# A decoder layer's cross attention moved from stacked bf16 operands in DRAM to fp32 operands in SBUF, 32 partitions per head, worked through in chunks of 512 tokens

**Profile.** How to read it: one execution, slowest core, us unless ns; L and a number is a source line. 1 busy time by engine, 2 the same in 40 slices (tenths; PEclk the granted TensorE clock), 3 DMA queues, 4 the chain that set the end, 5 groups by cost and what they waited for, 6 DMA issues and landing times.

```text
span 864.7 us, 12776 instructions
## 1 busy us (share of the span) xinstructions
PE 732.6 (85%) x3738; PEld 388.3 (45%) x3771; DVE 481.1 (56%) x1000; ACT 297.4 (34%) x462; POOL 181.5 (21%) x213
## 2 busy tenths in 40 slices
PE   5977699999899999662348978899999999989995
PEld 2633233343333333331232266565556666655563
DVE  2657698899789843662345585421133333332556
ACT  2532245656565567230007812011022222211221
POOL 5422021122113121422201200571000000017500
PEclk9989599999999999795557996999999999999998
DMA  9465545524533232387931469921022222213301
GB/s 265 148 146 153 120 93 125 114 66 103 115 78 81 66 89 55 101 127 134 119 33 54 140 209 350 337 106 38 0 74 86 89 87 90 86 60 104 103 24 49
DMA packets 89039, 95.45 MB, mean 110 GB/s; under 512 B 34740, under 2 KB 76545, under 8 KB 86660
## 3 DMA queue, kind: packets, MB, share of 16 engines
q1 hardware_dynamic: 81149, 82.72, 38.0%
q0 software_dynamic: 3072, 8.39, 3.0%
q10 hardware_dynamic: 4776, 3.82, 1.9%
HBM read 57.70 MB, written 36.81 MB: 109 GB/s over the span
## 4 chain that ended last, share of the span: by engine, by line
PE 64%; DVE 14%; DMA 10%; issue 7%; ACT 2%; POOL 1%; SPq 1%; DVEq 0%; another core or an unknown queue 0%; PEld 0%; ACTq 0%; POOLq 0%; PEldq 0%
PE PS L1166 12%; PE PS L1208 9%; PE PS L973 7%; DVE tops L1347 7%; PE PS L960 6%; PE PS L1176 6%; PE PS L1227 5%; PE PS L909 5%; DMA region_r<-xq_parts_d 3%; DMA xq_parts_d<-region_m 3%; PE PS L927 3%; PE PS L1061 2%; DVE region_s L1413 1%; PE PS L1198 1%; DMA o_cross_d<-region_s 1%
## 5 line engine op out<-in xcount | busy, mean ns | idle before, releaser
L795 ACT ACTIVATE region_r<-PS 128x1024 f32<-128x1024 f32 (+3 forms) x224 | 175.9, 839 | 107.2 <-PE PS L960 106.4
L1347 DVE TENSOR_REDUCE tops<-PS 128x1 f32<-128x512 f32 (+3 forms) x304 | 180.8, 650 | 26.1 <-PE PS L913 14.2
L909 PE MATMUL PS<-region_r 96*128 96x128 bf16 (+3 forms) x576 | 111.4, 284 | 14.0 <-DVE tops L1347 12.4
L1166 PE MATMUL PS<-feat_b,region_s 128*128 128x512 f32 (+1 forms) x256 | 118.3, 608 | 0.8 <-DVE region_m L1673 0.8
L973 PE MATMUL PS<-region_r 128*32 128x512 f32 (+3 forms) x896 | 99.4, 517 | 7.6 <-DVE region_s L1413 6.3
L960 PE MATMUL PS<-region_r 128*128 128x512 bf16 (+3 forms) x374 | 86.8, 327 | 7.0 <-DMA region_r<-region_r 4.6
L1208 PE MATMUL PS<-region_r,region_m 128*128 x188 | 88.7, 594 | 0.5 <-ACT region_m L857 0.4
L909 PEld LDWEIGHTS PS<-region_r 96*128 96x128 bf16 x576 | 44.6, 100 | 97.5 <-DVE tops L1347 78.6
L667 POOL TENSOR_SCALAR_AFFINE_SELECT region_r<-region_r 128x512 f32<-128x512 f32 x64 | 40.6, 634 | 181.6 <-ACT region_r L795 181.6
L1621 DVE TENSOR_TENSOR region_w<-region_m,PS 128x512 f32<-128x512 f32 x32 | 21.9, 688 | 99.8 <-PE PS L1166 99.8
L1166 PEld LDWEIGHTS PS<-feat_b,region_s 128*128 128x128 f32 x256 | 50.1, 197 | 51.9 <-issue 50.4
(11 more groups left out here) (141 smaller groups left out, 818.4 us busy)
## 6 DMA issues: line engine op xcount, KB each, us to landing
region_r<-in_rw_dram SPq DMA_DIRECT2D x12, 1024.0 KB, 12.1
slots_x_d<-ntop SPq DMA_DIRECT2D x8, 768.0 KB, 4.6
region_r<-xq_parts_d SPq DMA_DIRECT2D x12, 512.0 KB, 17.7
region_m<-slots_x_d SPq DMA_DIRECT2D x47, 128.0 KB, 2.0
slots_y_d<-region_m SPq DMA_DIRECT2D x47, 128.0 KB, 1.7
o_self_d<-region_s SPq DMA_DIRECT2D x16, 256.0 KB, 2.0
o_cross_d<-region_s SPq DMA_DIRECT2D x16, 256.0 KB, 2.0
q_parts_d<-region_m SPq DMA_DIRECT2D x8, 384.0 KB, 2.5
```

What stands on the lines that cost most here:

```text
L795: act.activation(probs[0:A.keys, st % A.slots, 2 * hp:2 * hp + 2, q0:CH], PS[0:A.keys, 2 + 2 * hp:4 + 2 * hp, q0:CH], ACT.Exp, scale=SCALE ...
L909: mm = pe.matmul(bank[:, a * w:(a + 1) * w], q_st[0:A.max_rows, p, h0 + a, i * P:(i + 1) * P], k_st[0:A.max_rows, p, h0 + a, k0:k0 + w], s ...
L1166: mm = pe.matmul(PS[:, 2 * (h % 2) + w, :], ws[:, k, h * P:(h + 1) * P], feat_b[:, k, bass.ds(n * CH, CH)], start=(k == 0), stop=(k == KD ...
L1347: v.tensor_reduce(tops[:, h0:h0 + nh, i, kc], PS[:, banks[k % len(banks)], 0:nh * w].rearrange("p (a w) -> p a w", a=nh), AX.X, ALU.max).t ...
```

**Starting point.**

| | before |
|---|---|
| median of 3 runs | 869.03 us (864.8 to 873.45) |
| the profiled execution, its own time | 866.84 us |
| its span | 864.7 us |
| TensorE busy with matmuls | 732.6 us (85%) |
| VectorE busy | 481.1 us (56%) |
| ScalarE busy | 297.4 us (34%) |
| GpSimd busy | 181.5 us (21%) |
| mean DMA rate | 110 GB/s |
| TensorE busy, in 345 to 532 us of the span | 116.23 us, at a mean granted clock of 0.74 |

**Task.**

```python
x = _layernorm(x + _L0_attn_ref(...))          # causal self attention, 16 heads of 16
def _L0_xattn_ref(q, k, v, attention_mask, Wq, bq, Wk, bk, Wv, bv, Wo, bo):
    qm = _split_heads(q @ Wq.T + bq)           # 2 x 16 heads x 1024 x 16
    km = _split_heads(k @ Wk.T + bk)           # 2 x 16 heads x 77 x 16
    vm = _split_heads(v @ Wv.T + bv)
    scores = jnp.einsum('bnlh,bnph->bnlp', qm, km) / np.sqrt(HEAD_DIM)
    scores = jnp.where(attention_mask[:, None, None, :], scores, MASK_FILL)   # -1e8
    attn = jax.nn.softmax(scores, axis=-1)
    out = jnp.einsum('bnlp,bnph->bnlh', attn, vm)
    return out.transpose(0, 2, 1, 3).reshape(B, L, D_MODEL) @ Wo.T + bo
x = _layernorm(x + _L0_xattn_ref(x, ctx, ctx, mask, ...))
x = _layernorm(x + _L0_ffn_ref(x, ...))        # 16 experts, top 2, and a shared expert
```

**Patch.** Self attention stays as it is. Cross attention has its own code in place of the shared routine. Each head takes 32 partitions: 16 of its dimensions, a row of ones against a row that holds the mask's fill, a row for the negated maximum against a row of -1, and zeros. `w_q` and `w_k` are widened to 512 columns for it, so a chunk's query projection makes 4 blocks of 128 rows. Queries (`xq`) and keys (`xk`) stay in SBUF as fp32. A head's score matmul uses its 18 rows; the maxima's matmuls take two heads each from 64 rows against a copy of the keys in blocks (`k2`, made by GpSimd). Maxima, attention, output projection and router are ordered by chunk of 512, the next norm of self attention's output between them. The output is moved from `xo_nrm` to `feat_a` by DMA inside SBUF, 16 transfers for each chunk. All output tiles use 2 PSUM banks in place of 4.

```diff
+            def project_queries(n):
+                for g in range(NG):
+                    if NG * n + g >= 2:
+                        pe.wait_ge(cs.queries_taken, NG * n + g - 1)
                     for k in range(KD):
-                        mm = pe.matmul(PS[:, 6 + m, :], wq_s[:, k, m * P:(m + 1) * P], feat_b[:, k, n * CH:(n + 1) * CH],
+                        mm = pe.matmul(PS[:, 6 + g % 2, :], wq_s[:, k, g * P:(g + 1) * P], feat_b[:, k, n * CH:(n + 1) * CH],
                                        start=(k == 0), stop=(k == KD - 1))
-                    mm.then_inc(projected, 1)
+                    mm.then_inc(cs.projected, 1)
...
+            def cross_units(n):
...
+                        for u in range(2):
+                            i = 2 * v + u
+                            for hp in range(2):
+                                out_ = PS[:, 2 + 2 * v + hp, 0:4 * SKV].rearrange("p (h u w) -> p h u w", h=2, u=2)[:, :, u, :]
+                                mm = pe.matmul(out_, xq[64 * hp:64 * hp + 64, n, g, i * P:(i + 1) * P], k2[64 * hp:64 * hp + 64, g, b, :, :],
                                                start=True, stop=True)
...
+            def cross_scores(n, g):
+                e, b = NG * n + g, n // CPB
+                for hp in range(2):
+                    if e:
+                        pe.wait_ge(cs.exp_done, 2 * e + hp - 1)
+                    for h in (2 * hp, 2 * hp + 1):
+                        mm = pe.matmul(PS[0:SKV, 2 + h, :], xk[32 * h:32 * h + XROWS, g, b, :], xq[32 * h:32 * h + XROWS, n, g, :],
+                                       start=True, stop=True)
+                    mm.then_inc(cs.scores_ready, 1)
+            def cross_attention(n):
+                pe.wait_ge(cs.top_rows_in[n], 16 * GH)
+                cross_scores(n, 0)
+                for g in range(1, NG):
+                    cross_scores(n, g)
+                    cross_values(n, g - 1)
+                cross_values(n, NG - 1)
...
+            turn(n1, 0)
+            project_queries(0)
+            turn(n1, 1)
+            project_queries(1)
+            cross_units(0)
+            out_projection(n1, 2, wo_s, oT_in, 16 * KD)
+            turn_cross_tops(0)
+            cross_units(1)
+            turn(n1, 2)
+            project_queries(2)
+            turn_cross_tops(1)
+            cross_attention(0)
+            out_projection(n1, 3, wo_s, oT_in, 16 * KD)
+            cross_units(2)
+            turn(n1, 3)
+            project_queries(3)
+            turn_cross_tops(2)
+            cross_attention(1)
+            cross_units(3)
+            out_projection(n2, 0, wxo_s, oxT_in, X_OUT)
+            turn_cross_tops(3)
+            cross_attention(2)
+            turn(n2, 0)
+            route(0)
+            out_projection(n2, 1, wxo_s, oxT_in, X_OUT)
+            cross_attention(3)
+            turn(n2, 1)
+            route(1)
+            for n in range(2, NCH):
+                out_projection(n2, n, wxo_s, oxT_in, X_OUT)
+                turn(n2, n)
+                route(n)
...
-            pool.memset(region_r[STACK:P, probs_at:stacks_at + NN * GH * S // 2], 0.0).then_inc(pads_zero, 1)
...
-                    for r, part in enumerate(QUERY_PARTS):
-                        src = xq_parts_d[part, NG * b:NG * (b + 1)].rearrange("g (d h) t -> d g (h t)", d=HD)
-                        sync.dma_start(xq_all[r * HD:(r + 1) * HD, NG * b:NG * (b + 1), :], src).then_inc(xq_in[b], 16)
...
+            normalise(n1, 0)
+            normalise(n1, 1)
+            take_cross_units(0)
+            add_block(n1, 2)
+            take_cross_units(1)
+            normalise(n1, 2)
+            cross_outputs(0)
+            add_block(n1, 3)
+            take_cross_units(2)
+            normalise(n1, 3)
+            cross_outputs(1)
+            take_cross_units(3)
+            add_cross(0)
+            cross_outputs(2)
+            normalise(n2, 0)
+            add_cross(1)
+            cross_outputs(3)
+            normalise(n2, 1)
+            for n in range(2, NCH):
+                add_cross(n)
                 normalise(n2, n)
```

More of the change, by code:

```diff
@@ L82, in bf16_bits @@
     return (bits + 0x7FFF + ((bits >> 16) & 1)) >> 16
[L85 to L98, removed]
+ONE_ROW, TOP_ROW = HD, HD + 1
+XROWS = HD + 2
 DIAGONAL = 2
 class Attention:
[L107 to L135, removed]
@@ new lines, in __init__ @@
+    def __init__(self):
+        self.units = []
+        for i in range(QT):
+            for kc in range((i + TPC - 1) // TPC):
+                w = min(CH, i * P - CH * kc)
+                per = CH // w
+                self.units += [(i, kc, h0, per, w) for h0 in range(0, GH, per)]
+            self.units.append((i, DIAGONAL, 0, GH, P))
+        order = ((0, 3, 1, 2), (0, 7, 6, 5, 4, 1, 2, 3))
+        self.steps = [(c, j, max(0, j - TPC * c) * P) for c in range(CPB) for j in order[c]]
+        self.unit_steps, self.top_step, self.next_step = 8, 8, 9
+        self.slots, self.lag, self.take_lag = 4, 2, 2
+        self.unit_banks, self.value_bank = (0, 1, 7), 6
@@ L136, in __init__ @@
         self.nu, self.ns = len(self.units), len(self.steps)
         self.last = [max(s for s, e in enumerate(self.steps) if e[0] == c) for c in range(CPB)]
[L138 to L141, removed]
+        self.diagonal = [s for s, (c, j, _) in enumerate(self.steps) if j >= TPC * c]
@@ L143, in units_of @@
+        assert (self.nu + 1) % len(self.unit_banks) == 0
     def units_of(self, s, quarter, first):
@@ L331, in decoder_layer, with __init__ @@
         class Signals:
[L336 to L339, removed]
+            def __init__(self, a):
+                self.stacks_in = sems(f"{a}_stacks_in", RING)
+                self.masked = sem(f"{a}_masked")
                 self.staged = sem(f"{a}_staged")
@@ L512, in self_attention, with store_cross_tops, give_cross_output @@
                     load_output(in_sems, dst_d, CPB + c)
[L514 to L530, removed]
+            def store_cross_tops(n):
+                sync.wait_ge(cs.tops_taken, n + 1)
+                for h in range(GH):
+                    dst = xq[32 * h + TOP_ROW:32 * h + TOP_ROW + 1, n, :, :].rearrange("o g (i t) -> o (g i) t", t=P)
+                    sync.dma_start(dst, xtop_T[NG * TPC * h:NG * TPC * (h + 1), n, :]).then_inc(cs.top_rows_in[n], 16)
+            def give_cross_output(n):
+                sync.wait_ge(n1.out_ready, TPC * (n + 1))
+                for g in range(NG):
+                    sync.wait_ge(cs.o_ready, NG * n + g + 1)
+                    for h in range(GH):
+                        r0 = GH * HD * (g % 2) + HD * h
+                        dst = feat_a[r0:r0 + HD, g // 2, n * CH:(n + 1) * CH]
+                        sync.dma_start(dst, xo_nrm[32 * h:32 * h + HD, g, :]).then_inc(oxT_in[n], 16)
             for n in range(NCH):
@@ L641, in _, with block_keys @@
                 part3(it)
-            def stage(A, s, n, p):
-                if A.causal:
-                    src = v_all[:, bass.ds(n, 1), :, :].rearrange("p o t (h d) -> p (o t) h d", d=HD)
-                    pool.tensor_copy(v_st[:, p, :, :, 0:HD], src).then_inc(s.staged, 1)
-                else:
-                    src = xv_all[:, bass.ds(n, 1), :].rearrange("p o (h d) -> p (o h) d", d=HD)
-                    pool.tensor_copy(v_st[:, p, 0, :, 0:HD], src).then_inc(s.staged, 1)
+            def block_keys():
+                pool.wait_ge(ctx_step, 9)
+                pool.memset(k2, 0.0).then_inc(k2_step, 1)
+                for h in range(GH):
+                    pool.wait_ge(k2_step, h + 1)
+                    pool.tensor_copy(k2[32 * h:32 * h + 32, :, :, h % 2, :], xk[32 * h:32 * h + 32]).then_inc(k2_step, 1)
+                pool.wait_ge(k2_step, 1 + GH)
+            block_keys()
+            def stage(A, s, n, p):
+                src = v_all[:, bass.ds(n, 1), :, :].rearrange("p o t (h d) -> p (o t) h d", d=HD)
+                pool.tensor_copy(v_st[:, p, :, :, 0:HD], src).then_inc(s.staged, 1)
             def scale_output(s, n, c):
@@ L718, in _, with scale_cross @@
                 pool.tensor_tensor(tiles, tiles, bo_b[:, None, :].to_broadcast([P, TPC, D]), ALU.add).then_inc(bias_added, 1)
-            pool.wait_ge(xk_in, 16 * (len(KEY_PARTS) + 1 + 3 * B))
-            cross_attention(CROSS, cs)
+            def scale_cross(n):
+                for g in range(NG):
+                    e = NG * n + g
+                    pool.wait_ge(cs.rec_ready, e + 1)
+                    blocks = xo_blk[:, e % 2, :].rearrange("p (q r) -> p q r", r=32)[:, :, 0:HD]
+                    rec = xo_rec[:, e % 2, :, None].to_broadcast([P, CH // 32, HD])
+                    pool.tensor_tensor(blocks, blocks, rec, ALU.mult).then_inc(cs.o_scaled, 1)
+            pool.wait_ge(v_taken, 2 * NCH)
+            pool.wait_ge(set_up, 5)
+            self_attention(SELF, ss)
+            add_bias(0)
+            add_bias(1)
+            add_bias(2)
+            scale_cross(0)
+            add_bias(3)
```

(200 more changed lines are left out.)

323 lines of the change are left out of this document (127 added, 196 removed).

**Estimate beforehand.** DMA waits bound the old stage; TensorE and VectorE in fixed order would bound the new. With 50 us of waits gone and added work in the open, 185 us becomes about 178; forecast 862 us, range 844 to 882.

**Outcome.** Slower: a run takes 4.6% more time than it did.

The changed kernel took 908.13 us, the median of 4 runs (905.39 to 913.48), against 868.99 us before (4 runs): a ratio of 1.0457, 95% interval 1.0386 to 1.0528. It is 39 us slower.

The account below looks back on a forecast made before the run.

Parts of the forecast that it names:

- The 50 us of waits on the queries' way through DRAM: Between self attention's end and the router's scores: DMA waits of 20.4 and 29.8 us for queries' parts both go.
- Heads in different row groups would run side by side: Cross attention's fp32 scores on TensorE: two heads at once, 0.92 us per matmul; a group costs about 2.8 us.
- A chunk's attention would take 12 us, and a middle chunk 37: Cross attention, chunk by chunk: attention some 12 us; with outputs, sum, maxima, norm, transposes and projection 37 us.
- A chunk's query projection: On TensorE, twice the rows: 3.7 us doubles to 7.4 us, 15 us more over four chunks.
- The order of the steps: Per chunk: attention, outputs, sum, maxima, norm, transposes, projection, attention, each handing over to the next.
- The stage would take 178 us: Self attention's end to the router's scores, laid end to end: about 178 us against 185, 7 us gained.
- The way to the slower side: Gaps lower TensorE's clock or row groups don't overlap: scores cost 27 us more, 885 us; slower by over 1%: 0.29.
- The maxima would cost 13 us more in the open: Cross attention's maxima on VectorE, 32 times 0.8 us, half formerly hidden behind the DMA wait: 13 us more.

**Why the prediction was wrong.**

The main cause of the measured outcome is TensorE's clock. The stage that the change rewrote runs from self attention's last output to the router's scores. In it the new cross attention kept TensorE busy for 181 of 223 us, at a mean granted clock of 0.71, much of it at 0.50, the lower of its two levels. Four heads' value matmuls, which the change left nearly as they were (77 rows in place of 128), took 1.9 us where they had taken 1.0. With 344 matmuls of 128 x 128 added whose result nobody reads, the clock was 0.92, values took 1.0 us, and the kernel took 891.8 us in place of 908.1; with as many of 18 rows and 32 outputs at the same places it took 941.7. Counted without the added work, the stage at the higher clock is about 181 us (an estimate), against 185 before the change and 223 after it. So the clock cost some 42 us, and even without that cost little of the 50 us of DMA waits would have been won (some 4 us, by that estimate): TensorE's part of the chain of waits in this stage grew from 67 us before the change to 167 after it, and to about 131 at the higher clock.

Point by point:

- The 50 us of waits on the queries' way through DRAM would go: right. No such wait is left in the chain, and the first transposes start 0.7 us after self attention's last output, where two norms had taken 6.6 us.
- Heads in different row groups would run side by side: right, and better than forecast. I had put two heads at 0.92 us; all four took 1.10 us at the full clock. With each head's scores on all 128 rows (its keys among zeros), one behind the other, four heads took 3.66 us, a ratio of 3.3. The Trainium skill, "TensorE: Matmul & The Clock Gate", section "Measured speedup vs the span model", gives 3.07 for four row groups of 32 rows and 512 columns; the trace roughly agrees.
- A chunk's attention would take 12 us, and a middle chunk 37: this is the step that failed, by the clock at which its matmuls were priced. The first chunk's attention took 18.3 us (410.3 to 428.6), at a mean clock of 0.61; with the wide matmuls added it took 14.6 us, though 36 of them stand in it. From its start to the next chunk's was 47 us. (The next two steps, with no query projection left in them, took 33 and 31.) A chunk's query projection, forecast at 7.4 us, took 7.1 at the full clock and 8.8 to 9.5 in the three chunks where the clock was low for part of it. The order of the steps was the one forecast; the lengths were those of matmuls at the full clock, added up for a stage that got it only in part.
- The stage would take 178 us: close to what it takes at the higher clock (181, the estimate above), 45 us short of what it took. The sum behind 178 is itemised for a middle chunk alone, so that it comes so close may be luck in part: what stands before the first chunk's attention and after the start of the last took 112 us of the 223. I read the old stage's mean clock of 0.74 as a risk and not as a term of the sum. It had cost little there: in the two DMA waits, 50 us, TensorE was busy for only 5.9 us, at 0.61 and 0.50. The new stage has nearly the same mean, 0.71, with TensorE on the chain.
- The way to the slower side was named, a lower clock, but for a wrong reason and too small. I blamed gaps, and gave the lower clock and row groups that don't overlap one price, 27 us on the scores alone (862 and 27 make 889, where I wrote 885). The row groups overlap, and the low clock was paid by values, projections, transposes and router as well. Gaps don't explain it: in the changed kernel the clock stayed at 0.50 through stretches in which TensorE was busy 4.00 us of 4.00, and with the narrow matmuls in the gaps it fell with no idle time ahead of it.
- The maxima would cost 13 us more in the open, on VectorE: near in size, but on the other engine. On the chain VectorE's maxima grew from 6.3 to 10.2 us, and the matmuls that feed them from 5.0 to 17.2.
- fp32 in place of bf16 is the second price: with scores and maxima in bf16 alone the kernel took 886.4 us, 22 us less, at the same low clock (0.68). The two prices overlap and can't be added, since fp32's passes at the half clock count in both. Forecast at the full clock, fp32 had seemed to fit into the 50 us gained.
- Not forecast: ahead of the stage TensorE waited 3 us for a step of VectorE that the change had moved behind a split. With that step moved forward alone, the wait vanished, and the kernel took 904.8 us, not clearly less than 908.1.

**What to carry to other kernels.**

A low mean clock in a stage is free while TensorE waits for DMA and dear once it works: before a wait is replaced by matmuls, price them at both clock levels, and look at which clock matmuls of that very shape were granted. Row groups pack small matmuls well, 1.10 us for four against 3.66, but look at the clock that they and their neighbours are granted: here projections, transposes and the router's matmuls paid as well. A cheap test is to add wide matmuls that nobody reads; if the kernel gets faster though it does more (891.8 us against 908.1 here), the clock was the price.

**What the runs showed of the hardware that was not expected.**

- The granted clock stood at 0.50 for 16 us on end (415 to 431 us) in which TensorE was busy for 15 of the 16. The Trainium skill, "TensorE: Matmul & The Clock Gate", section "HAM oscillation — how this bites in real kernels", puts a falling clock down to gaps in the engine's work. Here a wait of 1.66 us stood shortly before the fall, and 0.9 us of idle time in all in the 16 us after; and with the narrow matmuls added the clock fell from 1.00 to 0.50 at 517 to 518 us while the profile shows TensorE busy without a break from 506 to 522 us. The measurement decides.
- Matmuls of 18 rows and 32 outputs, added until TensorE was busy for 94% of the stage (248.26 of 262.82 us), left the clock at 0.67; the same number of 128 x 128 gave 0.92.
- Scores on 128 rows, most of them zeros on the keys' side, held 1.00 through attention where 18 rows in each of four row groups did not.
